# Four slots for the projection weights, semaphores by kind and half, and another global order of the steps

### What does this kernel compute?

```
# x: (4, 256, 256)
x = x + layernorm(attn(layernorm(x)))
x = x + layernorm(ffn(layernorm(x)))

def attn(x):                       # 16 query/key heads, 32 value heads, head size 128
    q, k, v, z, b, a = split(x @ W_qkvz.T, x @ W_ba.T)
    q, k, v = silu(causal_depthwise_conv4(concat(q, k, v)))
    beta = sigmoid(b)
    g = -exp(A_log) * softplus(a + dt_bias)
    h = chunk_gated_delta_rule(rmsnorm(q), rmsnorm(k), v, g, beta)
    h = norm_w * h * rsqrt(mean(h * h) + EPS) * silu(z)
    return h @ W_out.T

def chunk_gated_delta_rule(q, k, v, g, beta):
    M = tril(k_beta @ k.T, -1) * decay
    T = solve_triangular(eye + M, eye)            # by chunks
    ...                                           # v_new = T v_beta - T(k_beta e^g) state, out = q state + (q k^T decay) v_new

def ffn(x):                        # 2 shared and 32 routed experts, 256 -> 176 -> 256, top 6
    shared = mean over 2 of (relu(x @ w1 + b1) @ w2 + b2)
    gates = top-6 of softmax(x @ router_w + router_b), normed
    return shared + sum over 32 of gates * (relu(x @ w1 + b1) @ w2 + b2)
```

### Which lines change?

1. Projection weights have four slots in place of two. Slots 2 and 3 lie inside the tile of the mixture's first weights (its chunks 23 to 34 and 35 to 46), whose own data is loaded there once the last group of the slot has been projected. Groups 2 and 3 are loaded at the start; groups 4 to 7 once group p - 4 is through. The first 3 MB of the second weights are loaded after group 5 and no more after group 7.
2. The counters that several kinds or both halves of a step shared (fills, taps, key products, masks, norms and so on) become one semaphore for each kind or half, so that steps of different kinds can stand in any order within a group.
3. PLACES is another table: the same steps (1,054 places) in another order. Ahead of "ss" the kernel now also waits for the bank of the key products.

The diff, cut to its core (the remaining hunks put the new semaphores in where the old counters stood, as in the hunks shown):

```diff
@@ constants @@
+SLOTS = 4
+PER_SLOT = GW // HD * 2 * KT * HD // D
@@ PLACES (lines of ten of its kinds) @@
-    ("gate", 0): (1,), ("fill", "k"): (2, 53, 169, 237, 393, 529, 667, 786), ("gate", 1): (3,),
...
-    ("fill", "q"): (6, 68, 177, 253, 424, 561, 678, 804), ("gate", 2): (7,),
...
-    ("siluk", 0): (17, 82, 200, 304, 473, 584, 717, 857), ("fill", "v0"): (18, 81, 199, 281, 432, 575, 695, 828),
...
-    ("cap", 1): (41, 77, 119, 305, 379, 496, 627, 780), ("fill", "v1"): (42, 95, 214, 292, 446, 592, 723, 851),
...
-    ("w", 0): (79, 196, 344, 455, 571, 705, 824, 937), ("t", 0): (80, 207, 347, 465, 580, 724, 832, 940),
...
-    ("evict", "vt1"): (122, 126, 374, 405, 536, 660, 799, 998), ("fill", "z"): (127, 154, 322, 464, 606, 715, 867, 965),
...
-    ("weights", 0): (135, 168, 339, 476, 616, 725, 813, 816), ("w", 2): (136, 241, 370, 495, 625, 749, 865, 958),
...
-    ("y0", 0): (197, 331, 453, 570, 700, 827, 936, 1007), ("g", 0): (202, 334, 458, 577, 703, 831, 938, 1009),
...
-    ("proj", 0): (309, 477, 615, 741, 860, 972, 1041, 1050), ("proj2", 0): (315, 485, 630, 744, 879, 980, 1046, 1051),
...
-    ("owts", 0): (320, 568, 634, 750, 885, 986, 987, 988), ("acc", 0): (324, 492, 635, 774, 886, 1000, 1048, 1053),
...
+    ("fill", "k"): (1, 34, 191, 217, 310, 431, 542, 802), ("rows", 0): (3, 271, 294, 439, 501, 663, 167, 437),
...
+    ("fill", "q"): (10, 103, 132, 335, 343, 589, 674, 770), ("gate", 0): (11,),
...
+    ("gate", 1): (16,), ("fill", "v0"): (17, 92, 172, 250, 404, 481, 654, 816),
...
+    ("fill", "v1"): (43, 65, 198, 269, 395, 494, 713, 898), ("exp", 0): (44, 114, 246, 396, 514, 676, 745, 804),
...
+    ("fill", "z"): (77, 117, 292, 568, 695, 725, 941, 988), ("fill2", "z"): (78, 127, 324, 579, 703, 751, 965, 990),
...
+    ("n16", 1): (79, 190, 325, 443, 559, 697, 793, 905), ("w", 0): (80, 212, 326, 462, 565, 702, 819, 925),
...
+    ("y0", 0): (199, 329, 459, 563, 698, 818, 918, 1001), ("g", 0): (203, 332, 466, 572, 699, 820, 919, 1002),
...
+    ("weights", 0): (211, 411, 415, 715, 121, 110, 349, 309), ("y2", 0): (213, 348, 489, 585, 716, 843, 932, 1011),
...
+    ("ht", 0): (546, 571, 760, 825, 942, 954, 1030, 1049), ("proj", 0): (554, 604, 781, 827, 959, 1000, 1041, 1051),
...
+    ("acc", 0): (588, 625, 803, 851, 977, 1010, 1046, 1053), ("owts", 0): (590, 623, 795, 845, 975, 1008, 2, 192),
@@ build: slots @@
         w1s = sb("w1s", [P, NK, D])
+        wslots = [wt[:, q] for q in range(2)]
+        late_w1 = [NK - 2 * PER_SLOT, NK - PER_SLOT, NK]
+        for k0 in late_w1[:2]:
+            wslots.append(w1s[:, k0:k0 + PER_SLOT].rearrange("p k d -> p (k d)").rearrange(
+                "p (c s k n) -> p c s k n", c=GW // HD, s=2, k=KT))
@@ build: semaphores @@
+        s_wt = [sem(f"s_wt{i}") for i in range(SLOTS)]
...
-        s_fconv, s_fz, s_fkn, s_fvt, s_tap0, s_tap, s_siluk, s_siluv, s_siluq, s_z, s_sq, s_rsl, s_rs, s_kq, s_vt, s_v16, s_qsq = map(
-            sem, ("s_fconv", "s_fz", "s_fkn", "s_fvt", "s_tap0", "s_tap", "s_siluk", "s_siluv", "s_siluq", "s_z", "s_sq", "s_rsl", "s_rs",
-                  "s_kq", "s_vt", "s_v16", "s_qsq"))
-
-        s_kk, s_mask, s_cross, s_cap, s_exp, s_exb, s_nt, s_n16, s_nl, s_at, s_qx = map(
-            sem, ("s_kk", "s_mask", "s_cross", "s_cap", "s_exp", "s_exb", "s_nt", "s_n16", "s_nl", "s_at", "s_qx"))
+        s_fz, s_fkn, s_siluk, s_siluv, s_siluq, s_z, s_sq, s_rsl, s_rs, s_v16, s_qsq, s_exp, s_exb, s_at = map(
+            sem, ("s_fz", "s_fkn", "s_siluk", "s_siluv", "s_siluq", "s_z", "s_sq", "s_rsl", "s_rs", "s_v16", "s_qsq", "s_exp", "s_exb", "s_at"))
+
+        s_fill, s_tap0, s_tap = ({k: sem(f"{n}_{k}") for k in CONV} for n in ("s_fill", "s_tap0", "s_tap"))
+
+        s_fvt, s_vt, s_kq, s_kk, s_mask, s_cross, s_cap, s_nt, s_n16, s_nl, s_qx = (
+            [sem(f"{n}{i}") for i in range(2)] for n in ("s_fvt", "s_vt", "s_kq", "s_kk", "s_mask", "s_cross", "s_cap", "s_nt", "s_n16", "s_nl", "s_qx"))
@@ need @@
+        def need_both(eng, pair_of, p):
+
+            if p >= 0:
+                for one in pair_of:
+                    eng.wait_ge(one, p + 1)
@@ SyncE @@
+            def filled(p):
+                for k in CONV:
+                    need(sp, s_fill[k], p, 1, 1)
+                need(sp, s_fz, p, 1, 1)
+
             def load_weights(p):
-
-                need(sp, s_fconv, p - 2, 4, 4)
-                need(sp, s_fz, p - 2, 1, 1)
-                sp.dma_start(wt[:, p % 2].rearrange("p c s k n -> p (c s k n)"),
-                             wqkvz[:, p].rearrange("p c s k n -> p (c s k n)")).then_inc(s_wt[p % 2], 16)
+                filled(p - SLOTS)
+                sp.dma_start(wslots[p % SLOTS].rearrange("p c s k n -> p (c s k n)"),
+                             wqkvz[:, p].rearrange("p c s k n -> p (c s k n)")).then_inc(s_wt[p % SLOTS], 16)
...
             load_rows(1)
             load_rows(2)
+            load_weights(2)
             load_out_weights(0)
             load_out_weights(1)
             sp.dma_start(b1s[:], b1).then_inc(s_mw, 16)
             sp.dma_start(b2s[:], b2).then_inc(s_mw, 16)
             sp.dma_start(rws[:], rw.rearrange("(k p) n -> p k n", p=P)).then_inc(s_mw, 16)
             sp.dma_start(rbs[:], rb.partition_broadcast(P)).then_inc(s_mw, 16)
-            share = -(-NK // NP)
+            load_weights(3)
 
             def weights(p, _):
-                if p + 2 < NP:
-                    load_weights(p + 2)
-                load_first(share * p, min(NK, share * (p + 1)))
+                if p < NP - SLOTS:
+                    load_weights(p + SLOTS)
+                    load_first(late_w1[0] * p // SLOTS, late_w1[0] * (p + 1) // SLOTS)
...
-            need(sp, s_fconv, NP - 1, 4, 4)
-            need(sp, s_fz, NP - 1, 1, 1)
+            filled(NP - 3)
             load_second(0)
-
-            sp.wait_ge(s_kq, 2 * NP)
-            sp.wait_ge(s_fvt, 2 * NP)
+            for n in range(2):
+                filled(NP - 2 + n)
+                load_first(*late_w1[n:n + 2])
+
+            need_both(sp, s_kq, NP - 1)
+            need_both(sp, s_fvt, NP - 1)
             load_second(1)
@@ TensorE @@
-                    need(pe, s_tap, p, 24, 6 * CONV.index(k) + 6)
+                    need(pe, s_tap[k], p, 6, 6)
                 elif k == "z":
                     need(pe, s_z, p, 1, 1)
                 elif k == "kn":
                     need(pe, s_rsl, p, 1, 1)
                 else:
-                    need(pe, s_vt, p, 2, int(k[2]) + 1)
+                    need(pe, s_vt[int(k[2])], p, 1, 1)
...
-                dst, w = bank_of[k, p], wt[:, p % 2]
+                dst, w = bank_of[k, p], wslots[p % SLOTS]
...
-                        pe.wait_ge(s_wt[p % 2], 16 * (p // 2) + 16)
+                        pe.wait_ge(s_wt[p % SLOTS], 16 * (p // SLOTS) + 16)
...
-            def square_sums(p, _):
+            def square_sums(p, k):
                 need(pe, s_hsum, p, 1, 1)
                 need(pe, s_hz, p, 1, 1)
+                release_kq(before_kq["ss", k, p])
                 nc.tensor.matmul(KQ_BANK[:, :], ones, hsq[:, p % 2], start=True, stop=True).then_inc(s_ss, 1)
...
-            pe.wait_ge(s_w1, 16 * NP)
+            pe.wait_ge(s_w1, 16 * (SLOTS + 2))
@@ VectorE: taps @@
-                    i = CONV.index(k)
-                    if late == 1:
-                        need(dve, s_tap0, p, 8, 2 * i + 2)
                     for s in range(2):
-                        if late > 1:
-                            dve.wait_ge(s_tap, 24 * p + 6 * i + 2 * late - 3 + s)
+                        if late == 1:
+                            need(dve, s_tap0[k], p, 2, 2)
+                        else:
+                            dve.wait_ge(s_tap[k], 6 * p + 2 * late - 3 + s)
@@ GpSimd: cap @@
-                if s == 0:
-                    pool.wait_ge(s_row[p % 2], rows_loaded(p))
-                    need(pool, s_nt, p - 2, 2, 2)
-                    need(pool, s_at, p - 2, 1, 1)
-                    if p == 1:
-                        pool.wait_ge(s_gcol, 1)
+                pool.wait_ge(s_row[p % 2], rows_loaded(p))
+                need(pool, s_nt[s], p - 2, 1, 1)
+                need(pool, s_at, p - 2, 1, 1)
+                if p == 1:
+                    pool.wait_ge(s_gcol, 1)
```

More of the change, by code:

```diff
@@ L71 @@
 PLACES = {
-    ("gate", 0): (1,), ("fill", "k"): (2, 53, 169, 237, 393, 529, 667, 786), ("gate", 1): (3,),
-    ("fill2", "k"): (4, 56, 174, 244, 409, 543, 674, 791), ("eye", 1): (5, 38, 258, 395, 550, 662, 806, 916),
-    ("fill", "q"): (6, 68, 177, 253, 424, 561, 678, 804), ("gate", 2): (7,),
-    ("evict", "k"): (8, 62, 179, 248, 416, 551, 681, 795), ("eye", 0): (9, 25, 184, 311, 433, 545, 689, 818),
[3 rows of a table removed]
-    ("siluk", 0): (17, 82, 200, 304, 473, 584, 717, 857), ("fill", "v0"): (18, 81, 199, 281, 432, 575, 695, 828),
@@ L80 @@
-    ("cap", 0): (19, 66, 99, 183, 358, 450, 581, 758), ("evict", "q"): (20, 72, 192, 262, 431, 572, 692, 823),
[6 rows of a table removed]
```

(133 more changed lines are left out.)

### What does the profiler show before the change?

One profiled execution on the slowest core, in us unless ns is written; L12 is line 12 of the kernel. 1 busy time (PEld: TensorE's weight loads), 2 busy tenths in 40 slices (PEclk: granted clock), 3 DMA queues, 4 the chain that ended last, 5 costly groups with the idle time before them and its releaser, 6 DMA issues. The chain is left out here.

```text
span 310.5 us, 7234 instructions; the slowest of 8 cores (307.0 to 310.5 us)
## 1 busy us (share of the span) xinstructions
PE 277.2 (89%) x2709; PEld 232.4 (75%) x2709; DVE 207.6 (67%) x460; ACT 192.2 (62%) x350; POOL 149.7 (48%) x172
## 2 busy tenths in 40 slices
PE   1798769889999999999999989999898789999994
PEld 0677557767887887878878778797686467999882
DVE  2277971599987799789878787897754223434702
ACT  2268787764887887969986996788543461322000
POOL 1235983267079927986864785556390410000000
PEclk9999987999999999999999999999999999999999
DMA  4957011675104661527192090703007980061000
GB/s 120 316 173 211 4 69 50 256 227 184 34 13 150 250 170 36 204 103 184 41 341 83 17 348 13 253 2 99 7 2 223 332 310 2 2 263 43 2 0 17
DMA packets 12298, 40.01 MB, mean 129 GB/s; under 512 B 2404, under 2 KB 7016, under 8 KB 10728
## 3 DMA queue, kind: packets, MB, share of 16 engines
q1 hardware_dynamic: 12264, 39.55, 38.7%
HBM read 39.36 MB, written 0.18 MB: 127 GB/s over the span
## 5 line engine op out<-in xcount | busy, mean ns | idle before, releaser
L568 PE MATMUL fill<-xT,wt 128*128 128x256 f32 (+2 forms) x384 | 78.4, 348 | 2.0 <-DVE sil L1091 1.4
L568 PEld LDWEIGHTS fill<-xT,wt 128*128 128x128 f32 x384 | 60.9, 200 | 9.1 <-DVE sil L1091 2.4
L1091 DVE SCALAR_TENSOR_TENSOR sil<-fill,cw,sil 128x255 f32<-128x255 f32 (+1 forms) x144 | 58.7, 472 | 5.1 <-ACT sil L847 5.1
L1135 DVE CAST_PREDICATED t<-levm,x_bank 128x512 f16<-128x512 uint8 x48 | 34.0, 708 | 23.4 <-PE x_bank L644 22.0
L1359 POOL TENSOR_SCALAR ex<-grow,za 128x128 f32<-128x128 f32 x56 | 39.5, 720 | 0.7 <-DVE nt L1121 0.7
L1146 DVE CAST_PREDICATED u<-levm,wt_bank 128x512 f16<-128x512 uint8 x48 | 33.7, 703 | 2.1 <-PE wt_bank L651 1.3
L954 ACT ACTIVATE x<-x_bank 128x512 f16<-128x512 f32 x40 | 23.8, 594 | 17.2 <-PE x_bank L621 16.8
L847 ACT ACTIVATE sil<-fill,cw 128x256 f32<-128x256 f32 x48 | 20.4, 472 | 9.8 <-PE fill L568 9.7
L1402 POOL TENSOR_TENSOR hsq<-hsq,qsq 128x512 f32<-128x512 f32 x8 | 10.2, 1274 | 31.2 <-ACT hsq L976 31.2
L621 PEld LDWEIGHTS x_bank<-t,n 128*128 128x128 f16 x384 | 16.8, 98 | 10.1 <-DVE t L1135 6.8
L621 PE MATMUL x_bank<-t,n 128*128 128x64 f16 x384 | 19.5, 194 | 3.1 <-DVE t L1135 2.8
(11 more groups left out here) (199 smaller groups left out, 635.0 us busy)
## 6 DMA issues: line engine op xcount, KB each, us to landing
wt<-wqkvz SPq DMA_DIRECT2D x7, 1536.0 KB, 9.0
w1s<-w SPq DMA_DIRECT2D x7, 768.0 KB, 10.4
wo<-wout SPq DMA_DIRECT2D x8, 512.0 KB, 6.7
grow<-rowsc SPq DMA_DIRECT2D x7, 512.0 KB, 5.0
wt<-w SPq DMA_DIRECT2D x1, 3072.0 KB, 14.8
t<-eye SPq DMA_DIRECT2D x12, 128.0 KB, 2.5
u<-eye SPq DMA_DIRECT2D x12, 128.0 KB, 2.7
sil<-w SPq DMA_DIRECT2D x1, 1536.0 KB, 19.3
```

The lines of the kernel that those rows point to most:

```text
L568: mm = nc.tensor.matmul(dst[:, at_col:at_col + TOK - first], w[:, c, s, kt], xT[:, kt, first:TOK], start=(kt == 0), stop=(kt == KT - 1))
L1091: nc.vector.scalar_tensor_tensor(out=dst, in0=src, scalar=c, in1=dst, op0=ALU.mult, op1=ALU.add).then_inc(s_tap, 1)
L1135: nc.vector.copy_predicated(halves(t16[:, p % 2], n)[:, :, :, 0], by4(2 * n, n), packed(X_BANK, n)).then_inc(s_tup, 1)
```

### How fast was the old version?

| | us |
|---|---|
| time, median of 3 (lowest to highest) | 311.75 (311.42 to 312.66) |
| profiled execution, span of its slowest core | 310.5 |
| TensorE busy | 277.2 (89%) |
| VectorE busy | 207.6 (67%) |
| ScalarE busy | 192.2 (62%) |
| GpSimd busy | 149.7 (48%) |

### What did the forecast say?

Where the change acts TensorE was taken as the limit, though not everywhere (busy 277.2 of 310.5 us). Early idle, late idle, clock and new waits: 311.75 - 2 - 1.5 - 1 + 1 = 308.3 us, 8 in 10 between 302.5 and 315.

### What happened to the run time?

Slower: a run takes 0.99% more time than it did.

The changed kernel took 315.07 us (314.0 to 316.18, four runs) against 311.82 us (311.42 to 312.66, four runs) for the kernel before: the ratio is 1.0099, with a 95% interval of 1.0068 to 1.0131. It is slower by 1%; 308.3 was forecast, and 315.07 lies just outside the range.

What follows compares the result with a forecast made beforehand.

Steps and rivals of the forecast that it cites:

- the late first weights at a price of 0: Mixture's first weights: last 3 MB arrive later, but behind the last group's chain and two layer norms, so 0 us.
- early idle time: From 32 to 60 us TensorE idles 6.2 us; the new order of steps was to win 2 us of it.
- the late one: From 230 to 260 us TensorE idles 4.8 us; the new order was to win 1.5 us of it.
- there is little to win: Middle of the kernel: from 100 to 120 us TensorE idles only 0.94 us in 20, so no gain was counted.
- 1 us of clock won: Ten microseconds within 32 to 60 us at granted clock 0.68 lose about 2.4 us; 1 us of that won back.
- 1 us for new small waits over eight groups: Attention's eight groups: a charge of 1 us in total for small waits that the new order adds.
- The strongest way to the other side: In-order queues: one wrong neighbour costs 0.6 us in each group, nothing won at the ends, 316.5 us; slower by over 0.5%: 0.24.

### Why was the prediction wrong?

**The main cause.** The changed kernel is slower (315.07 us against 311.82) because the mixture's first weights, of which two pieces of 1.5 MB now cannot be loaded before the last projections, landed at 264.1 us, 2.6 us after TensorE wanted them. They were issued at 239.0 us, though their slots were free by 232.4, since SyncE's queue first had to pass a load of output weights that the new order put late, and they stood behind 3 MB of second weights that are needed only 21 us later. Behind the wait TensorE's mean granted clock was 0.66 from 260 to 270 us, so part of that stretch ran at 1.2 GHz in place of 2.4, and its next 28 matmuls took 5.8 us in place of 3.4. With the first weights issued ahead of the second ones and nothing else changed, the kernel took 310.56 us: 4.5 us of cost (4.1 by the ratios to the kernel before), more than the whole loss of 3.25. With the wait filled by matmuls on constants it took 313.12, 1.5 to 2.0 us less, and the 28 matmuls took 3.3 us again: about half of the cost is the clock.

**The step that failed: the late first weights at a price of 0.** The prediction saw that these 3 MB arrive later and set their wait to 0, because it stands behind the last group's chain and two layer norms. That room is there (30.5 us from the last projection to the first hidden matmul before), but what had to fit was not 3 MB from the last projection on. It was 3 MB behind another 3 MB, from the moment on at which an in-order queue got to them: 6.6 us of late issue and 24.6 us to landing. The Trainium skill, page "DMA: Bandwidth & Descriptors", section "Queues, rings and completion order", says that each DMA engine consumes the descriptors of a ring in ring order. The trace agrees: as second in line the two pieces took 22.4 us from issue to landing (median of the two), and with their places turned 12.7 us, and no core waited for them. The wait needed both the late issue and the 3 MB ahead: with the old order, where they stood behind the 3 MB too but were issued at 233.3 us, no core waited either.

**The idle times that the prediction meant to win were won, and others that it left out were lost.** It took 2 us of TensorE's early idle time (32 to 60 us) and 1.5 us of the late one (230 to 260 us) as won, and said of the middle that there is little to win. Read between the same steps in both kernels (medians of the cores), TensorE idles 2.75 us less from the inverse of group 0 to that of group 1 (6.80 to 4.05; about 0.9 us of it is an estimate for eight more matmuls on constants that now stand there, as sixteen take 1.9 us), and 1.5 us less from the inverse of group 7 to the router (5.9 to 4.4). But it idles 0.6 us more ahead of the inverse of group 0 and 3.3 us more between the inverses of groups 1 and 7. The sum is 0.4 us (28.1 to 27.7), and the router starts 1.0 us earlier. The loss in the middle, priced at nothing, is in every run with the new order; which of the moved steps makes it was not tried.

**Ahead of group 0's inverse the new order lost 3.0 us.** It puts the last gate step, which takes a logarithm and an exponential, behind the first silu of ScalarE. That makes three table loads of 1.28 us before the norms of group 0 where one stood, and TensorE waits 2.6 us for the normed keys. With one table for both functions asked for ahead of that step (and the first weights issued ahead), the inverse of group 0 started at 33.0 us in place of 36.9, and the kernel took 308.42 us, 2.1 less than without that line. The Trainium skill, page "ScalarE: Activation LUTs", sections "Table sets: the hidden batching unit" and "What ACT_TABLE_LOAD costs", says that a logarithm followed by an exponential needs one load, as one set has both, and puts a switch at 1283 ns for the load plus about 1380 ns of drain. Here the load took 1.28 us as it says, but the two functions got a load each where none was asked for by hand, and behind a load the next activation began within 0.02 us, so the trace decides: 1.28 us a load.

**1 us of clock won: missed.** The term came from one core: from 40 to 50 us the kernel before shows a granted clock of 0.68 on its slowest core, 0.83 on three others and 1.00 on four. In the changed kernel all eight show 1.00 there, but five show 0.83 to 0.85 from 20 to 30 us, in which the wait of 2.6 us lies, six show 0.83 to 0.88 from 60 to 70, behind a wait of 3.4 us for VectorE, and seven show 0.66 or 0.83 from 260 to 270.

**With both losses mended the new order is faster.** Without the late weights and the two table loads the kernel took 308.42 us (ratio 0.9901); the same slots and semaphores with the old order and no late table load took 311.67 (1.0000). So the order and what comes with it is worth 1.0%, about 3 us. That 308.42 is so near the 308.3 forecast is in part luck: the forecast leaves out the 3.3 us of new idle time in the middle, and its 1 us of clock won is not in the traces.

**1 us for new small waits over eight groups: a wait was found, but in one place.** With four slots and the finer semaphores in the old order the kernel took 313.67 us, 2 us more than with one semaphore less ahead of the silu of the values (311.67). With two semaphores to wait for, a table load of 1.28 us ran behind the waits and not during them, TensorE stood 1.0 to 1.5 us at the transposes of group 1's values, and its clock was lower in that stretch (0.90 for 0.95). It is one event in group 1 and not a small cost in each group. In the changed kernel's own order no load stands ahead of group 1's silu of the values, so no run shows these 2 us as part of its loss. It has another wait instead, 3.4 us for VectorE's u up to 59.5 us, with the next eight fills at 3.33 us (1.99 is usual in the trace). It does not come from the finer semaphores: the VectorE instruction ahead of u took 4.79 us and not 0.69, while GpSimd worked without a gap, and ended 0.54 us behind GpSimd's last. No run took it away, and its cause is open.

**The strongest way to the other side**, given as one wrong neighbour in each of eight groups at 316.5 us, came near in time and not in mechanism. The attention with its later output sides ended 1.0 us earlier than before. The 3.3 us of new idle time in the middle may be of that kind, which no run separates; what made the kernel slower acted through the queue that issues the loads.

### What carries over to other kernels?

A load that moves later is priced by when the in-order queue that issues it reaches it and by the bytes ahead of it, not only by when its buffer is free; data needed first are issued first. When a wait ahead of a matmul stage grows to 2.6 us, count the slower matmuls behind it as well, here about as much again. In a new order of steps, count ScalarE's table switches on the first chain, and see what stands between a table load and the wait that it used to run under. Compare idle times between the same steps in both kernels, over all of them: a stretch can get shorter because its work moved away.

### What did the runs show of the hardware?

- In group 1, where the silu of the values had one semaphore to wait for, the automatic table load ahead of it ran during the wait (load from 41.44 to 42.72 us, activation at 42.93). With two, the load started only after the wait (44.41 us, 1.55 us of idle ahead of it). The same kernel with one semaphore again went back to the first form and gave 2.0 us back.
- A logarithm and an exponential on the same engine, 0.3 us apart, drew a table load of 1.28 us each, and a third followed for the function that came next, until the table that holds both was asked for by hand; then one load served all.
- Filling a wait of 2.6 us with 24 matmuls on constants kept the granted clock at 1.00 and the next 28 matmuls at 3.29 us, while the idle wait left them at 5.81 and the clock of those 10 us at 0.66.
- VectorE's product of two f32 operands of 128x512 in SBUF, 0.69 us as a rule, took 4.6 to 5.2 us on all eight cores of every run with the new order while GpSimd worked without a gap, and ended 0.55 us behind GpSimd's last instruction of that run of work. Others of 2.38 us in the changed kernel and of 1.45 and 1.97 us in the kernel before ended the same 0.55 us behind a GpSimd instruction. No run changed GpSimd's work, so the cause is argued from these times alone.
